# Causal attention of a latent-attention layer: slots of two heads at once in place of units of one head, and row sums turned on TensorE

## What was changed

A pair is now two half steps (`k`) of four query blocks, and a half step four slots (`slot`, `at` = 0 to 3). In one slot TensorE runs the scores of both heads of a block, then the turned blocks of both heads of the slot before, then fillers, which are fewer and larger: four outputs in slot 0 of a first half, for instance. ScalarE runs the exponentials of a head before it puts down that head's turned blocks; VectorE masks both heads before it puts down. The ring has three banks as before. The row sums of a half are turned by one TensorE transpose, inverted as rows, and written to DRAM with 512 bytes in a row. The prologue computes the latents, queries, keys and values of the first half of the tokens ahead of those of the second half and makes all queries of the first pair; VectorE no longer waits for the 2 MB load of `y` ahead of its first mask; and at the end four outputs stand ahead of the last attend. `n_hi` and `n_lo` have two buffers.

```diff
-UNITS = 2 * T
-LAG = 2
+
+
+HALVES = 2 * PAIRS
+SLOTS = 4 * HALVES
...
+def turned_names(slot):
+
+    i = block_of(slot)
+    return [f"t{slot}.{h}.{c}" for h in range(2) for c in range(pieces(i))]
+
+
+def slot_jobs(slot):
+
+    k, at = slot // 4, slot % 4
+    n = k // 2
+    names = turned_names(slot - 1) if slot > 0 else []
+    if at == 0 and k >= 1:
+        names.append(f"s{k - 1}")
+    nxt, old = n + 1 < PAIRS, n >= 1
+    if k % 2 == 0 and at == 0:
+        names += [f"m{n + 1}"] * nxt + [f"o{n - 1}.{i}" for i in range(4)] * old
+    if k % 2 == 0 and at == 3:
+        names += [f"a{n + 1}.0", f"b{n + 1}.0"] * nxt
+    if k % 2 == 1 and at == 0:
+        names += [f"o{n - 1}.4", f"o{n - 1}.5"] * old
+    if k % 2 == 1 and at == 2:
+        names += [f"n{n}"] + [f"a{n + 1}.1", f"b{n + 1}.1"] * nxt
+    if k % 2 == 1 and at == 3:
+        names += [f"o{n - 1}.6", f"o{n - 1}.7"] * old
     return names
...
-        unit, c = (int(n) for n in name[1:].split("_"))
-        return "dve" if c == 1 or (pieces(unit) == 1 and unit % 2 == 1) else "act"
-    return {"a": "raw", "b": "raw", "k": "key", "v": "act"}.get(name[0], "dve")
+        slot, h, c = (int(x) for x in name[1:].split("."))
+        return "dve" if c == 1 or (pieces(block_of(slot)) == 1 and h == 1) else "act"
+    return {"a": "raw", "b": "raw", "k": "key", "v": "act", "s": "inv"}.get(name[0], "dve")
...
-                with nc.allow_non_contiguous_dma(reason="a column of sums becomes rows"):
-                    sp.dma_start(inv_dram[c, :, :].rearrange("h (i p) -> p (h i)", p=P), inv_col[:, 8 * c:8 * c + 8]
-                                 ).then_inc(inv_written, 16)
...
+            def write_inverse(k):
+                sp.wait_ge(inv_ready, k + 1)
+                sp.dma_start(inv_dram[k % 2, :, :].rearrange("h (i p) -> (h i) p", p=P), inv_row[:, k % 2, :]
+                             ).then_inc(inv_written, 16)
...
+            def turn(slot, h):
+                i = block_of(slot)
+                pe.wait_ge(exped, 2 * slot + h + 1)
+                for c in range(pieces(i)):
+                    o = open_job(f"t{slot}.{h}.{c}")
+                    for j in blocks(i, c):
+                        mm = pe.transpose(o[:, (j - 4 * c) * P:(j - 4 * c + 1) * P], probs(slot, h)[:, j * P:(j + 1) * P],
                                           id32[:, :])
                     mm.then_inc(job_done, 1)
 
-            def attend(n, c, lo, hi):
+            def turn_sums(k):
+                o = open_job(f"s{k}")
+                pe.transpose(o[:, 0:P], sum_col[:, k % 2, :], id32[:, :]).then_inc(job_done, 1)
...
-            def filler(g, u):
-                nxt, old = g + 1 < PAIRS, g >= 1
-                if u == 0:
-                    query(g, 1, 0, g)
-                if u == 1:
-                    query(g, 1, 1, g)
-                if u == 2 and old:
-                    fuse_out(g - 1, g)
-                if u == 2 and nxt:
-                    fuse_q(g + 1, g)
...
-                if u == 8 and old:
-                    output(g - 1, 0, g)
-                    output(g - 1, 1, g)
-                if u == 9 and old:
-                    output(g - 1, 2, g)
...
+            def first_half(n, at):
+
+                nxt, old = n + 1 < PAIRS, n >= 1
+                if at == 0 and old:
+                    turn_sums(2 * n - 1)
+                if at == 0 and nxt:
+                    fuse_q(n + 1)
+                if at == 0 and old:
+                    output(n - 1, 0)
+                    output(n - 1, 1)
+                    output(n - 1, 2)
+                    output(n - 1, 3)
+                if at == 1 and old:
+                    start_attend(2 * n - 1)
+                    attend(2 * n - 1, 0, 4)
+                if at == 2 and old:
+                    attend(2 * n - 1, 4, 8)
+                if at == 3 and nxt:
+                    query(n + 1, 0, 0)
+                    query(n + 1, 0, 1)
+
+            def second_half(n, at):
+                nxt, old = n + 1 < PAIRS, n >= 1
+                if at == 0:
+                    turn_sums(2 * n)
+                if at == 0 and old:
+                    output(n - 1, 4)
+                    output(n - 1, 5)
+                if at == 1:
+                    start_attend(2 * n)
+                    attend(2 * n, 0, 4)
+                if at == 2:
+                    fuse_out(n)
+                if at == 2 and nxt:
+                    query(n + 1, 1, 0)
+                    query(n + 1, 1, 1)
+                if at == 3 and old:
+                    output(n - 1, 6)
+                    output(n - 1, 7)
...
+            latent(0)
+            fuse_q(0)
+            pe.wait_ge(ld_k, UNF)
+            key(0)
+            pe.wait_ge(c_hi_set, 2)
+            pe.wait_ge(dve_freed, free_at("cq0.1"))
+            query(0, 0, 0)
+            query(0, 0, 1)
+            value(0)
+            pe.wait_ge(ld_id, 3 * UNF)
+            o = open_job("mask")
+            pe.matmul(o[:, 0:P], causal16[:, :], id16[:, :], start=True, stop=True).then_inc(job_done, 1)
+            pe.wait_ge(ld_x1, UNF)
+            latent(1)
+            key(1)
             pe.wait_ge(c_hi_set, 4)
-            pe.wait_ge(dve_freed, free_at(None, "cq1_1"))
-
-            for g in range(PAIRS):
-                for u in range(UNITS):
-                    score(g, u)
-                    turn(g, u)
-                    filler(g, u)
-
-
-            turn(PAIRS, 0)
-            turn(PAIRS, 1)
-            fuse_out(PAIRS - 1, PAIRS)
-            start_attend1(PAIRS - 1, PAIRS)
-            attend(PAIRS - 1, 1, 0, 8)
-            for i in range(T):
-                output(PAIRS - 1, i, PAIRS)
+            pe.wait_ge(dve_freed, free_at("cq1.1"))
+            query(0, 1, 0)
+            query(0, 1, 1)
+            value(1)
+
+            for k in range(HALVES):
+                for at in range(4):
+                    slot = 4 * k + at
+                    score(slot, 0)
+                    score(slot, 1)
+                    if slot > 0:
+                        turn(slot - 1, 0)
+                        turn(slot - 1, 1)
...
+            turn(SLOTS - 1, 0)
+            turn(SLOTS - 1, 1)
+            turn_sums(HALVES - 1)
+            for i in range(4):
+                output(PAIRS - 1, i)
+            start_attend(HALVES - 1)
+            attend(HALVES - 1, 0, 8)
+            for i in range(4, 8):
+                output(PAIRS - 1, i)
...
-                for u in range(UNITS):
-                    put_down(g, u)
-                    exponentials(g, u)
-                    extra(g, u)
...
+                    for h in range(2):
+                        exponentials(slot, h)
+                        if slot > 0:
+                            put_down(slot - 1, h)
...
-                for u in range(UNITS):
-                    mask_unit(g, u)
-                    put_down(g, u)
-                    extra(g, u)
...
+                    mask_unit(slot, 0)
+                    mask_unit(slot, 1)
+                    if slot > 0:
+                        put_down(slot - 1, 0)
+                        put_down(slot - 1, 1)
...
+            def invert(k):
+                o = job(f"s{k}")
...
+                dve.reciprocal(inv_row[:, k % 2, :], o[0:8, 0:P]).then_inc(inv_ready, 1)
...
-            dve.wait_ge(ld_y, UNF)
```

More of the change, by code:

```diff
@@ L35, with width, pieces, block_of @@
 BIG = 3.0e38
[L38 to L53, removed]
+def width(i):
+    return P * (i + 1)
+def pieces(i):
+    return 2 if width(i) > BANK else 1
+def block_of(slot):
+    return 4 * (slot // 4 % 2) + slot % 4
 RING = (4, 5, 6)
 ATT_BANK = 7
-PRE = {"cq0_0": 0, "cq0_1": 1, "cq1_0": 2, "cq1_1": 3, "m": 4, "ka": 5, "a_0": 6, "b_0": 7, "kb": 0, "mask": 1,
-       "v_0": 2, "v_1": 3}
+PRE = {"cq0.0": 0, "cq0.1": 1, "m0": 4, "ka": 5, "a0.0": 6, "b0.0": 7, "v0": 2, "mask": 3, "cq1.0": 0, "cq1.1": 1,
+       "kb": 4, "a0.1": 5, "b0.1": 6, "v1": 2}
 LAST_OUT = (4, 5, 6, 0, 1, 2, 3, 4)
[L64 to L72, removed]
-    nxt, old = g + 1 < PAIRS, g >= 1
[L74 to L78, removed]
+def turned_names(slot):
[18 more added lines that the diff above has]
+        names += [f"o{n - 1}.6", f"o{n - 1}.7"] * old
     return names
@@ L94, in plan @@
[L94 to L98, removed]
-        else:
[L100 to L112, removed]
+    done, freed, holds, table, ring = 0, {"act": 0, "dve": 0, "raw": 0, "key": 0, "inv": 0}, {}, {}, 0
@@ new lines, in plan @@
+    names = [*PRE, *(x for slot in range(SLOTS) for x in slot_jobs(slot)), *turned_names(SLOTS - 1), f"s{HALVES - 1}",
+             *(f"o{PAIRS - 1}.{i}" for i in range(T))]
+    for name in names:
+        if name in PRE:
+            bank = PRE[name]
+        elif name.startswith(f"o{PAIRS - 1}."):
+            bank = LAST_OUT[int(name[-1])]
+        else:
+            bank, ring = RING[ring % 3], ring + 1
+        who = evictor(name)
+        done += 1
+        freed[who] += 1
```

(224 more changed lines are left out.)

529 lines of the change are left out of this document (206 added, 323 removed).

## What the kernel has to compute

```python
scores = jnp.einsum('bhsr,btr->bhst', q_lat, c_kv) + jnp.einsum('bhsd,btd->bhst', q_rope, k_rope[:, 0])
scores = scores / jnp.sqrt(jnp.float32(DN + DR))
causal = jnp.tril(jnp.ones((s, s), dtype=bool))
scores = jnp.where(causal, scores, jnp.finfo(scores.dtype).min)
probs = jax.nn.softmax(scores, axis=-1)
out_lat = jnp.einsum('bhst,btr->bhsr', probs, c_kv)
wuv = w_uv.reshape(H, DV, KVL)
out = jnp.einsum('bhsr,hdr->bhsd', out_lat, wuv)
out = out.transpose(0, 2, 1, 3).reshape(b, s, H * DV)
return out @ w_out
...
x = _layernorm(x + _L0_attn_ref(...), axis=-1)
x = _layernorm(x + _L0_ffn_ref(...), axis=-1)
```

## Baseline

| | before |
|---|---|
| median time | 826.13 us |
| profiled execution, time | 823.69 us |
| its span | 821.9 us |
| TensorE matmul busy (PE) | 767.0 us, 93% |
| TensorE weight load busy (PEld) | 569.0 us, 69% |
| VectorE busy (DVE) | 458.1 us, 56% |
| ScalarE busy (ACT) | 448.8 us, 55% |
| GpSimd busy (POOL) | 397.1 us, 48% |
| mean granted TensorE clock | 0.974 |

### Its profile

One profiled execution on the slowest core, in us unless ns is written; L12 is line 12 of the kernel. 1 busy time (PEld: TensorE's weight loads), 2 busy tenths in 40 slices (PEclk: granted clock), 3 DMA queues, 4 the chain that ended last, 5 costly groups with the idle time before them and its releaser, 6 DMA issues.

```text
span 821.9 us, 12445 instructions
## 1 busy us (share of the span) xinstructions
PE 767.0 (93%) x4305; PEld 569.0 (69%) x4305; DVE 458.1 (56%) x1077; ACT 448.8 (55%) x1004; POOL 397.1 (48%) x336
## 2 busy tenths in 40 slices
PE   7938998999999999999999999999999999896866
PEld 3726676776868686868686868777777767574654
DVE  0614564565647474746465655565565656564566
ACT  1326646565656565666565666666565756561324
POOL 0018435646465555556464646464646463620360
PEclk9959999999999999999999999999999999998988
DMA  7261151303030211212130212131313120200002
GB/s 281 52 184 28 27 176 27 85 20 90 15 96 14 79 31 48 64 31 79 16 96 13 84 27 84 27 85 27 84 27 84 26 56 20 49 14 14 1 1 102
DMA packets 54830, 48.57 MB, mean 59 GB/s; under 512 B 37872, under 2 KB 38512, under 8 KB 54512
## 3 DMA queue, kind: packets, MB, share of 16 engines
q1 hardware_dynamic: 54768, 47.78, 21.2%
HBM read 35.83 MB, written 2.23 MB: 46 GB/s over the span
## 4 chain that ended last, share of the span: by engine, by line
PE 85%; DMA 5%; DVE 4%; ACT 2%; POOL 2%; SPq 1%; issue 1%; ACTq 0%; DVEq 0%; POOLq 0%
PE bank_ps L512 16%; PE bank_ps L503 15%; PE bank_ps L488 10%; PE bank_ps L492 8%; PE bank_ps L490 8%; PE bank_ps L535 4%; PE bank_ps L537 3%; PE bank_ps L536 3%; PE bank_ps L601 2%; PE bank_ps L451 2%; PE bank_ps L521 2%; DMA swp<-raw 2%; PE bank_ps L464 2%; PE bank_ps L466 2%; PE bank_ps L467 2%; PE bank_ps L465 2%
## 5 line engine op out<-in xcount | busy, mean ns | idle before, releaser
L1029 DVE CUSTOM_DVE_ANT_0 bank_ps<-bank_ps,maskrow 128x128 f32<-128x128 f32 (+7 forms) x256 | 195.7, 765 | 226.6 <-PE bank_ps L492 212.2
L785 ACT ACTIVATE probs_sb<-bank_ps,low_col 128x128 f32<-128x128 f32 (+7 forms) x256 | 189.9, 742 | 116.9 <-DVE low_col L1029 111.8
L774 ACT ACTIVATE turned<-bank_ps 128x512 f32<-128x512 f32 (+1 forms) x192 | 104.3, 543 | 147.4 <-PE bank_ps L503 145.3
L503 PE MATMUL bank_ps<-id,probs_sb 128*128 128x128 f32 x1152 | 169.4, 274 | 3.9 <-ACT turned L774 3.7
L503 PEld LDWEIGHTS bank_ps<-id,probs_sb 128*128 128x128 f32 x1152 | 138.4, 141 | 18.4 <-ACT turned L774 3.9
L512 PE MATMUL bank_ps<-turned,values 128*64 128x512 f32 (+3 forms) x768 | 141.7, 498 | 0.0
L488 PE MATMUL bank_ps<-key_hi,q_hi 128*128 128x512 f32 (+5 forms) x384 | 119.6, 365 | 19.2 <-ACT probs_sb L785 13.8
L930 POOL TENSOR_TENSOR q_lo<-raw,q_hi 128x512 fp32r<-128x512 f32 x62 | 79.6, 1285 | 101.6 <-ACT q_hi L749 99.3
L488 PEld LDWEIGHTS bank_ps<-key_hi,q_hi 128*128 128x128 f32 x384 | 69.7, 189 | 74.8 <-ACT probs_sb L785 37.8
L492 PE MATMUL bank_ps<-key_hi,q_lo 128*128 128x512 f32 (+5 forms) x384 | 111.0, 343 | 0.0
L490 PE MATMUL bank_ps<-key_lo,q_hi 128*128 128x512 f32 (+5 forms) x384 | 110.8, 342 | 0.0
(11 more groups left out here) (152 smaller groups left out, 967.9 us busy)
## 6 DMA issues: line engine op xcount, KB each, us to landing
qw_sb<-in_qw SPq DMA_DIRECT2D x16, 576.0 KB, 6.4
ow_sb<-in_ow SPq DMA_DIRECT2D x16, 576.0 KB, 5.2
swp<-raw SPq DMA_DIRECT2D x132, 64.0 KB, 2.0
att<-inv_rows SPq DMA_DIRECT2D x64, 128.0 KB, 3.3
turned<-in_xT SPq DMA_DIRECT2D x4, 512.0 KB, 6.1
y<-in_x SPq DMA_DIRECT2D x1, 2048.0 KB, 9.5
out<-turned SPq DMA_DIRECT2D x8, 256.0 KB, 2.0
cos_sin<-in_tables SPq DMA_DIRECT2D x1, 1024.0 KB, 11.1
```

Source lines behind the costliest of these rows:

```text
L503: mm = pe.transpose(o[:, (j - 4 * c) * P:(j - 4 * c + 1) * P], probs(unit)[:, j * P:(j + 1) * P], id32[:, :])
L774: act.activation(turned(unit, 0), o[:, 0:n * P].rearrange("p (j q) -> p j q", j=n), ACT.Copy).then_inc(act_freed, 1)
L785: act.activation(by_piece(probs(u), u), score_ps(u), ACT.Exp, scale=-1.0, bias=low_col[:, u:u + 1], accum_out=sum_col[:, column(u):column( ...
L1029: dve.tensor_tensor_reduce(out=o, in0=o, in1=by_piece(maskrow[:, S - width(u):], u), scale=-SCALE, scalar=BIG, op0=ALU.add, op1=ALU.min, a ...
```

## On the chip

Change in run time: +4.5%.

The changed kernel takes 862.59 us (median of four runs, 861.97 to 862.86) against 824.3 us (four runs, 822.36 to 826.85): a ratio of 1.0452, 95% interval 1.042 to 1.0483. It is slower, by some 38 us. The profiled execution has a span of 860.1 us, against 821.9.

What follows compares the result with a forecast made beforehand. The prediction took TensorE to bound the kernel through the middle. Its terms, 826 + 73 + 4 - 13 - 19 - 8, gave 863 us, lowered to 857 because waits partly hide each other; range 826 to 888.

Steps and rivals of the forecast that it cites:

- the waits for a bank: Middle, TensorE in wide slots: the fourth turned bank and second output wait on ScalarE's copies; 4.6 us a pair, 73 us added.
- the correction for waits that hide each other: On the summed time: such waits partly hide each other, so 863 us was lowered to 857.
- a price for changes between kinds of operand: Middle, TensorE: eight fewer changes a pair between turned blocks and split operands, 0.1 us each, 13 us saved.
- Turned sums: Middle, TensorE: the 32 turned row sums add 4 us.
- Head: Start of the kernel: the 13.6 us hole behind the load of y goes and first loads are shorter; 19 us saved.
- Tail: End of the kernel: the 9.21 us scatter of the sums becomes a write in rows under outputs; 8 us saved.
- The rival of the forecast: Middle: ScalarE and VectorE get ahead in long-filler slots, waits under 2 us a pair, 812 us; faster by over 0.5%: 0.14.

## Afterwards

### Why the prediction was right

The forecast was 857 us, in a range of 826 to 888, and slower with a chance of 0.80; 862.6 were measured. Its main step, the waits for a bank, was right in mechanism and size. Two smaller steps were wrong, as told below.

A slot, here, is one block of 128 queries of both heads of a pair; there are eight in a pair of heads. Turned blocks are the exponentials of the slot before, turned on TensorE in blocks of 128 x 128; up to four of them, a piece, go into one PSUM bank, and ScalarE or VectorE copies the piece out.

**The main cause: waits for a bank that ScalarE frees late.** The turned blocks and the fillers (the pair's other matmuls, all but attend) share three banks. The change made TensorE open four pieces of turned blocks in a row in a wide slot, and made ScalarE run the exponentials of a head ahead of the copy that frees the first of those banks. The trace after shows 107 waits of TensorE on these copies, 50.3 us, where there was one before, and a pair of heads takes 47.03 us in place of 42.81. With the order on all engines put back to head by head, ScalarE copying first, and everything else left as changed, the kernel took 801.5 us: 61 us less than with the change. With only ScalarE's order put back it took 829.0, so its order costs 33.6 us where both heads' scores come first, and 81.3 where TensorE and VectorE go head by head (882.8 against 801.5). ScalarE's order is what hurts in either arrangement. The grouping on TensorE and VectorE, which were only changed together, is no second cost to be added to it: with ScalarE copying first it costs 27.6 us, with the exponentials first it saves 20.2.

The Trainium skill, page "Perfetto Trace Analysis", section "Optimization Strategy", says that the same gap, coming back again and again on the engine that should be saturated, can mean that there is not enough SBUF or PSUM for the next tile. The trace agrees as to the place, seven gaps of 0.15 to 0.7 us in each pair, each ended by a copy out of PSUM. But with the same three banks and another order two gaps, drawn 0.2 and 0.3 us long, were left in a pair. What more banks would have done was not run.

**Size of the waits: 73 us forecast, some 73 found.** For the slot of 1024 columns the forecast had a wait of 0.85 us ahead of the fourth piece of turned blocks, which would start 3.30 us after the first head's scores, and one of 0.7 before the second output. In the trace the last three blocks start 3.34 us after those scores (213.15 to 216.49). Counted from start to start rather than by the idle time that is drawn, TensorE lost 0.8 and 0.6 us there. Over one pair the same count gives 4.8 us, against 4.6 forecast: 0.95, 0.88, 0.84, 0.83, 0.61, 0.38 and 0.32 in the seven places. A loss is the time from start to start less what the same step takes without a wait, 0.109 us for a turned block (eleven, each drawn 0.27 us long, are drawn 1.36 us together at 214.52) and 0.23 for a matmul of 512 columns; the second start after a wait comes later too (0.33 us in place of 0.23, 218.07 to 218.40) and is counted. With 107 waits at seven a pair, 15 to 16 pairs have them, which makes some 73 us. The trace draws only 3.2 us a pair as idle, since the first 0.16 us of each wait are covered by the drawn ends of the matmuls before.

The total hides one place that was not foreseen. The forecast put the waits where both heads have two pieces each. The longest, 0.95 us, stands where they have one each: the turned sums take the third bank there, and the output behind them waits (195.53). The forecast had counted TensorE's time for the sums and not their bank.

**A step that was wrong: the correction for waits that hide each other.** The sum was 863 us, and 6 us were taken off it for that. The losses do not hide each other, they add: 42.81 us a pair before, 4.8 of losses, 0.2 of turned sums and 0.7 saved (next paragraph) make 47.1, and 47.03 were measured. That the sum itself is met within a microsecond is partly luck, as other terms were off by 1 to 2 us in both directions.

**Another: a price for changes between kinds of operand.** The forecast took 0.1 us off for each of eight changes a pair between turned blocks and split operands, 13 us, because the first matmul behind turned blocks is drawn 0.48 us long and the next 0.40. No such price shows. In the kernel before, seven turned blocks start at 217.28 and the second matmul of the output behind them at 218.28: 1.00 us, and 7 x 0.109 + 0.23 is 0.99. The first output matmul does take 0.31 us to the next one, but it is drawn 0.03 us after the last block in place of 0.11, and the two cancel. Nor does the way back cost anything: in the kernel after, six score matmuls start at 213.15 and the turned blocks behind them at 214.52, 6 x 0.23. What the grouping did save is at attend, which was cut into five groups a pair and now into three. Attend of 16 matmuls in two groups before, and in one after:

```profile
186.38 0.27 PE L503 MATMUL bank_ps<-id,probs_sb 128*128 128x128 f32 x1
186.58 1.94 PE L512 MATMUL bank_ps<-turned,values 128*64 128x512 f32 x8
188.45 0.44 PE L488 MATMUL bank_ps<-key_hi,q_hi 128*128 128x384 f32 x1
188.73 0.33 PE L490 MATMUL bank_ps<-key_lo,q_hi 128*128 128x384 f32 x1
...
189.38 1.94 PE L512 MATMUL bank_ps<-turned,values 128*64 128x512 f32 x8
191.25 0.44 PE L488 MATMUL bank_ps<-key_hi,q_hi 128*128 128x384 f32 x1
```

```profile
226.91 3.65 PE L527 MATMUL bank_ps<-turned,values 128*64 128x512 f32 x16
230.49 0.44 PE L488 MATMUL bank_ps<-key_hi,q_hi 128*128 128x384 f32 x1
```

The matmuls take 1.87 us twice before and 3.58 once after, 0.15 us less. Each group costs 0.09 us more on its way in (0.20 from a turned block to attend in place of 0.11) and 0.11 on its way out (0.28 for the first score matmul of 384 columns in place of 0.17). That is 0.35 us a group, 0.7 a pair and 11 us over 16 pairs. So the term came out near its size for a reason that the forecast did not have. **Turned sums: 4 us forecast, 3.5 found**, two a pair at 0.11 us of TensorE.

**Head: 19 us forecast, about 20 found.** With the order put back, the matmuls that fuse the query weights of a next pair come for the third time at 121.78 us, before at 142.22. Of these 20 us, 13.6 are the hole behind the 2 MB load of y, which no longer stands ahead of the first mask. A later part was not foreseen: in the second pair of the kernel before, TensorE stood still for 3.7 us, on ScalarE, which waited 7.0 us for the rotated queries; their transfer had been issued behind the loads for the feed-forward part. That gap is not in the new order.

**Tail: 8 us forecast, about 6 found.** From the last fused query weights to the end the kernel before needs 165.9 us (821.9 - 655.99) and the one with the order put back 160.0. The row sums were written in single elements in 9.21 us at the end; they are written in rows now, under four outputs. TensorE stood still for 7.5 us there before, and the second half of the outputs still waits: 3.4 us ahead of the fifth.

Together: 824.3 + 73 + 4 - 11 - 20 - 6 = 864, and 862.6 were measured. **The rival of the forecast** (waits of under 2 us a pair, 812 us) needed ScalarE to get ahead in slots with long fillers. It does not get ahead in the slot of 1024 columns: its exponentials begin only when this slot's scores and mask are done, and it had been idle for 2.15 us before them.

### What to carry to other kernels

- When two engines share a small ring of banks, write down for each bank which instruction of the emptying engine stands just ahead of the copy, and what that one waits for. A copy whose input is ready should not stand behind an instruction whose input is made in the same slot: here that order alone was worth 34 us in one arrangement and 81 in the other.
- Grouping saves only at some changes of kind: here 0.35 us for each group of attend matmuls that was merged into another, and nothing between turned blocks and split operands. It also opens more banks at once. Count the banks that are open at the widest point before grouping; the order of the emptying engine has to change with it, and the two are to be tried together, as each alone can mislead (head by head on TensorE and VectorE made it 20 us worse with the exponentials first, and 28 us better with the copy first).
- On a pipelined engine read short waits from start to start of known groups, not from the idle time drawn (4.8 us against 3.2 a pair here). Price a change of kind in the same way, over both sides of it: the drawn length of one matmul, 0.48 us against 0.40, showed a cost that is not there.

### What the runs showed of the hardware that was not expected

The busy time hardly sees short waits. With ScalarE's order alone put back a pair is 1.5 us longer than with all engines put back, 3.5%, yet TensorE's busy time in the stretch from 300 to 600 us is nearly the same. Windows; the columns are the stretch in us, then busy time and instructions of PE, PEld, DVE, ACT and POOL, granted clock, DMA share, GB/s. ScalarE's order alone put back:

```profile
300.00:600.00 300.00, 294.86 (x1688) 217.90 (x1688) 180.80 (x403) 163.90 (x403) 163.48 (x138) 1.00 0.17 51
```

All engines put back:

```profile
300.00:600.00 300.00, 296.39 (x1745) 223.90 (x1742) 182.08 (x408) 180.56 (x411) 165.22 (x140) 1.00 0.17 53
```

The number of matmuls that ran in the stretch tells the two apart, 1688 against 1745 (3.4%), and the busy time, 98.3% against 98.8%, does not. The turned blocks show why: 128 x 128 is drawn at 0.27 us, and the next starts 0.11 us later. The Trainium skill, page "TensorE: Matmul & The Clock Gate", section "Part 4: PE-mode transpose", gives about 275 ns for a transpose of 128 x 128 in one kernel (bf16 there, fp32 here), most of it the latency of reading SBUF. The mean duration here, 277 ns in the kernel after, agrees; no run here shows what it is made of.
